# A causal mask carried by spare rows of keys and queries instead of a second matmul per diagonal block

## What was changed

The mask moves into 13 spare dimensions of each head's 32 rows. `kpad` is filled at the start with a strip of constants in those rows, tiled over all key blocks, and key loads write 19 rows instead of 32. The same dimensions of `tok` are filled with powers of two, so that turned queries times keys give a huge negative number above the diagonal. Turned queries are evicted twice for the first pass, as they are (`qtd`, for diagonal blocks) and with those rows multiplied by zero (`qta`); `qtb` is multiplied likewise. The mask matmul and `maskb` are gone. To make room `x1` takes the place of `x_res`, whose load waits for the last output of the batch element before. All orders are new.

```diff
-        x1 = sb("x1", [P, NT, D])
+        x1 = x_res
+        qtd = sb("qtd", [P, 2, T], BF16)
...
+                    else:
+                        sp.wait_ge(kpad_zero, g + 1)
                     for h in range(GH):
-                        sp.dma_start(kpad[HR * h:HR * h + HR, g, h, :],
-                                     ktall[HR * g:HR * g + HR, :]).then_inc(kpad_in[g], 16)
+                        sp.dma_start(kpad[HR * h:HR * h + HR - MASK_ROWS, g, h, :],
+                                     ktall[HR * g:HR * g + HR - MASK_ROWS, :]).then_inc(kpad_in[g], 16)
             load_x(0)
+            sp.dma_start(mask[:], masks).then_inc(mask_in, 16)
...
-                sp.wait_ge(x1_ready, FROM + b * NT)
+                sp.wait_ge(out_ready, FROM + b * NT)
                 sp.dma_start(x_res[:], of_batch(x_d, b)).then_inc(res_loaded, 16)
...
-                mm = nc.tensor.matmul(psA[:, bank, :], qta[:, g % 2, qi * P:(qi + 1) * P],
-                                      kpad[:, g, :, j * P:(j + 1) * P], start=True, stop=(j < qi))
-                if j == qi:
-                    mm = nc.tensor.matmul(psA[:, bank, :].rearrange("p (h k) -> p h k", h=GH), identb[:],
-                                          maskb[:].rearrange("p (a k) -> p a k", a=1).to_broadcast([P, GH, P]),
-                                          start=False, stop=True)
+                turned = qtd if j == qi else qta
+                mm = nc.tensor.matmul(psA[:, bank, :], turned[:, g % 2, qi * P:(qi + 1) * P],
+                                      kpad[:, g, :, j * P:(j + 1) * P], start=True, stop=True)
...
-                nc.scalar.activation(qta[:, g % 2, :], src.bitcast(BF16), copy).then_inc(qta_ready, 1)
+                nc.scalar.activation(qtd[:, g % 2, :], src.bitcast(BF16), copy).then_inc(qtd_ready, 1)
+                nc.scalar.activation(qta[:, g % 2, :], src.bitcast(BF16), ACT.Identity,
+                                     scale=not_mask).then_inc(qta_ready, 1)
...
-            def clear_keys(g):
-                nc.scalar.activation(kpad[:, g, :, :].rearrange("p h t -> p (h t)").bitcast(F32),
-                                     zero[:].to_broadcast([P, GH * T // 2]), copy).then_inc(kpad_zero, 1)
+            def set_keys(g):
+                nc.scalar.activation(kpad[:, g, :, :].rearrange("p h (n k) -> p (h n) k", k=P),
+                                     mask[:, 0:P].rearrange("p (a k) -> p a k", a=1).to_broadcast(
+                                         [P, GH * NT, P]), copy).then_inc(kpad_zero, 1)
...
+                elif t == 3:
+                    act.wait_ge(mask_in, 16)
+                    act.wait_ge(tok_zero, 1)
+                    for g in range(NG):
+                        nc.scalar.activation(tok[:, :, GH * g:GH * g + GH, HR - MASK_ROWS:],
+                                             mask[:, P:P + GH * MASK_ROWS].rearrange("p (a h r) -> p a h r", a=1, h=GH).to_broadcast(
+                                                 [P, NT, GH, MASK_ROWS]), copy).then_inc(tok_masked, 1)
+                elif t == 4:
+                    set_keys(0)
+            def first_keys(b):
+                turn_keys(b)
+                for g in range(1, NG):
+                    set_keys(g)
```

More of the change, by code:

```diff
@@ L38 @@
 NA, NQ = len(A_UNITS), len(QUADS)
+MAX_ROWS = 3
+MASK_ROWS = HR - HD - MAX_ROWS
+MASK_KEYS = 3
 NDIAG = NT
@@ L129 @@
 TENSOR_START = ordered((
-    "EEPEPEPEPEPEPEoPPKWWmmmmmmmmWmmmmmmmmmmmmmmmmmmmmmmmmmmWmmWWq"), START_STEPS)
+    "EEPEPEPEPEPEPEPoPKmmmmmmmmmWmmmmmmmmmmmmmmmmmmmmmmmmWmmmWWWWq"), START_STEPS)
 TENSOR_FIRST = ordered((
-    "Qmsssmmmsmssssmmmsvmmmsssvssmssmsssmvvsmsmssmmvmmmsssmmstsmmvmmssmssmmssmmvvmssmmmsssmmssvsssmqsvsms"
-    "smssmmmssvvmssmmssvssmmsstssmmsssmmsssmmvvvmmssQmsssmmmvssmmmsssvmmmtsssvsmmvmsmssmmsssvsssmmsqsssvv"
-    "ssmmsssmmssmvssmmmtsmssvmmsssmssssvvvssbssmmmvmmsssmbmmssmmsssmmtssmmmsssvvmmmvsmmsssmsssssEvEsPsssq"
@@ L135 @@
-    "vvvEPssEPEssPEPEsssPsssEPsPsssvsssvvvsstKtsssbvwssMMwsMMssswswsMsvsssvssMssTsMsssvsvvTMMsssssTMMvvTt"
-    "MMGbMOMwMMwwGOwGOMGOGOMTGMTTMTOGOGOMGMdMMdMOGMMOGOMMGOMMdMdMMMddNdd"), FIRST_STEPS)
-TENSOR_WHOLE = ordered((
[L138 to L142, removed]
@@ L143 @@
-TENSOR_LAST = ordered((
[L144 to L148, removed]
+    "msmsssmmmsssQmmssmvmmmssvsssmmsssmsmssmmssvsmssvmmmvmmvmssmsmmtsssmmmssmsssmmsmssmsmvvvmsssqssmmvsmm"
@@ new lines @@
+    "ssssmmsssvvmsmmssmsvsssmmssmvmsssmmtsssmmvvQmssmvmmmssssmmmvsmssmsmsmssmsmmtsmmvssmmssvssssqssmmssvv"
+    "msssmmmsvvmmssmstmssvsssmmvsssmmmsssssmmbssvmmvssmsvsmmssbmmsssvsmsssmmmvssmsmmssssmssmmssvvtsssvEvv"
+    "EPEqPEsssPEsPEsssPssEPsEssPssssPsssvvvvKttsssbMMvMwssswMswsvsssswssMssvssMvMsssvTsssssTMMsssvMvvTtTM"
+    "MGbMMOMMwMwMGwwOGOGOGOGMMTTOTTMMGOGOGMdMOGOMMGOMMGMMdOMdMdMMMMddNdd"), FIRST_STEPS)
+TENSOR_WHOLE = ordered((
+    "mssssmsssmmsssmsmsmvmmmsvssmmssssmmsmvvmQmssmsmmvmmtsmmsssmmvsssmmmsvmmsssmmsmssmmssvvssmmmsssqsvssm"
+    "msmsssmvvssmmsmsstssmsmmsvsssmQsssmmmvvmmssvmmsssmmvsssmmmsstsmsmmssvmsssmmmssvmmsssmvvssmmssqmssmsv"
+    "msssmmsmssvvmmsssmtsmmsssvsssmmmbsssmvmmsssvvmmmsssvsmmsmbsssmvmssmmsstmmsssmmsvmmsssmvsssEvssEPEsss"
+    "qvvvPEsssPEPssEPEsssPEsssPsssPsssssvvvvKtsstsbvMwMsswsssMwMssvMssswsssvsssMMsssvTMMssssTsssvvvTvMMTt"
+    "MMGbMOwMMwMGwwOGOGOMGOMTGTOTMTMMGOGMOMdMMdMGOMMGOGOGMMOMdMMdMMddNdd"), STEPS)
@@ L150 @@
+TENSOR_LAST = ordered((
+    "sssmmsssQsssmmmvmmssvsmmsssmmssssmmvssmmsvmssmssmmmssmmvsmmssmmstsmmssmvmssmmmsssvmsssmmsvvvmmmsqsvs"
+    "smmmsssmvssmmstsmmssmvmmssvsssmmsssssmmmvvsssmQmmsssvmssmsmsmmvvmsmmssstmmssmmsvsssmmsvsssmmmvssqsss"
+    "mmmvssmmsmsmsvmsssmssmmtsmmsssvsssvsssvvsmsmmssvmmsssmmbsssmmmvmmsssmmvmmssmbssmmmtsssssvsssssqvssss"
+    "vssvvsssvssssstsssvvvssstbssswssswssswsvssswsssvvvsTsssssTssvTsssssTvvvGtOGbOGwOwGwOGwTOGTTTOGOGOddG"
+    "OGOGdOGOddddd"), STEPS)
 SCALAR_START = ordered((
-    "EEEEPPEEPEEPPPKWWWWWWq"), START_STEPS, SCALAR_STEPS)
+    "EEEEPEEEPEPPPKWWWWWWq"), START_STEPS, SCALAR_STEPS)
@@ L152 @@
 SCALAR_FIRST = ordered((
-    "QsssssssssssssssssssssvsssssssssssssssssssssssqsssssssssvsssssssssssssssssvsssssQsssssssssssssssssqs"
-    "ssssssssvsssssssssssssssvbsssssssbsssssssssssssssssEssssqEEvssEEEssEssssEsssssssssvssKsbssssssssssss"
-    "sssssssssssTTsssssTvTbgpgpggTppgTTTpgpggpgpgppggppN"), FIRST_STEPS, SCALAR_STEPS)
+    "ssssssssssssssssssssssvssQsssssssssssssssssssssqsssssssvssssssssssssssssvQssssssssssssssssssssssssss"
+    "sqssssvssssssssssssssssbssvssssssssssssssssssssssbsssssEvEEqEssssEEssssEssEsssssssssvKsssbssssssssss"
@@ L156 @@
+    "ssssssssTssssssssTvTTgbpgpgpgggTTTTpppgggpppggpgppN"), FIRST_STEPS, SCALAR_STEPS)
 SCALAR_WHOLE = ordered((
-    "ssssssssssssssssssssvQssssssssssssssssssssssssqssssssvsssssssssssssssssssvsQsssssssssssssssssssssssq"
-    "ssssssssvsssssssssssssbvbsssssssssssssssssssssssssEEsssssEqssssEvEsssEsssEEsssssssssvKssbsssssssssss"
-    "sssssssssssTsssssTvTTgbpgpggTTggTppTpggppgppggppgpN"), STEPS, SCALAR_STEPS)
+    "ssssssssssssssssssssvQssssssssssssssssssssssssqsssssssvsssssssssssssQssssvssssssssssssssssssssssssqs"
@@ L160 @@
+    "ssssssssvssssssssssssbssssvsssssbssssssssssssssssEEsssEsssqEsvssEsEssEssEsssssssssssvKsbssssssssssss"
+    "sssssssssTsssssssTTvTgbpggpggTTgTppTppggpgppggpgppN"), STEPS, SCALAR_STEPS)
 SCALAR_LAST = ordered((
-    "sssssssssssQsssssssssvsssssssssssssssssssssssssqssssssssssvsssssssssssvsssssssQsssssssssssssssssssss"
-    "ssqvsssssssssssssssssssssvsssssssssbssssssssbssssssssqsssssssvsssssssssssvssssbssssssssssssssTssssTs"
-    "ssssssTsssTvgpgbgppggTTTpTgppggppggppggpp"), STEPS, SCALAR_STEPS)
+    "sssssssssQsssssssssssssssssvsssssssssssssssssssqssssssvssssssssssssssssvsssssssssQsssssssssssssssssq"
@@ L165 @@
+    "ssssssssssvssssssssssssssvsssssssssbsssssbsssssssssssqsssssssvsssssssssssvsssbssssssssssssssssssTsss"
+    "TsssTsssssTvggpbpgpggTTgTpTppggppggppggpp"), STEPS, SCALAR_STEPS)
 VECTOR_START = ordered((
-    "PPRRPPRRPPRRoPPRRzzzmmmmmmmmmmmmmmmmmmmmmmmmmmmmmmmmmmmmi"), START_STEPS)
+    "PPRRPPRRPPRRPoPRRzzzmmmmmmmmmmmmmmmmmmmmmmmmmmmmmmmmmmmmi"), START_STEPS)
 VECTOR_FIRST = ordered((
-    "mmmmmmmmmmmmmAAmmmmmmmmmmmmmmmmmtnmmmmmmAimmmmmAmmmBmmmmmmmmmmmtnmmmmmmmmmmmmtCnmmAmmmiCAmmmmmmmmmmm"
@@ L169 @@
-    "CmmmmtnAABCmmmmmmmmmmmmtmmCmmmmmmnmiCPRCPPRRPPCRPRRPPRRtntnwyMMZwMyrZawyrxXaZwMMycrZaxrxaXXMMclxcXlM"
-    "MclMMltnMMMgMwyMZwyMrwZaxyrZwagxyrZMaXggxXrcXaxlXccMlclglMggMMgMMMdMdgDDMMgffMMggMMdDMdMfDMMfdIDdDff"
+    "AAAAmmmmmmmmmmmmmmmmmmmmmmmmmmmtmmmmmmmmnmimmmmmmmmmmmmmmmmmtnmmmmBmmmAmmmmmmmmmmmmitnmmmmAmmmmmmmmt"
+    "AnmmAmmmmmmmmBmmmmCmCCmmmmmmmmmCCtiCnPRPCCPRPRRPPRRPPRRtntnMMwMyZwrywyaZZxMrwraayxXxMZMXXcMcrlaxMMXl"
+    "cMcltlnMMMMgMwMyZMwryaZwyrZawgyxxZgrMraXXgacxxXXclclclMMlggMMggMMdDgfMMgMMMMdDggfdDMMMMdfDMMfdDIdDff"
@@ L171 @@
     "dDdDff"), FIRST_STEPS)
 VECTOR_WHOLE = ordered((
-    "mmmmmmmmmmmmmmmmmmmmmmmmtmmmnmmmmmmmmmimmmmAmmAmmmAAmmmmtnmmmmmmmmmBmmmmmmmmmmmmAmmtinmAmAmmmmmmmmmt"
```

(69 more changed lines are left out.)

## The program it belongs to

```python
qk = jnp.einsum('bhtd,bhsd->bhts', xq, xk)
qk = jnp.where(causal[None, None], qk, -jnp.inf)
attn = jax.nn.softmax(qk, axis=-1) * N_EMBED ** (-0.5)
o = jnp.einsum('bhts,bhsd->bhtd', attn, xv)
...
x = x + _layernorm(attn_ref(_layernorm(x), Wq, bq, Wk, bk, Wv, bv, Wo, bo))
x = x + _layernorm(ffn_ref(_layernorm(x), w1, w2, w3))
```

## Where the time went without the edit

| quantity | before |
|---|---|
| median of three runs | 789.19 us |
| profiled execution | 788.74 us, span 786.3 us |
| TensorE busy | 718.3 us (91%) |
| VectorE busy | 638.2 us (81%) |
| ScalarE busy | 475.6 us (60%) |
| GpSimd busy | 250.5 us (32%) |
| granted TensorE clock, mean | 0.99 |

### Its profile

How to read it: one execution, slowest core, us unless ns; L and a number is a source line. 1 busy time by engine, 2 the same in 40 slices (tenths; PEclk the granted TensorE clock), 3 DMA queues, 4 the chain that set the end, 5 groups by cost and what they waited for, 6 DMA issues and landing times.

```text
span 786.3 us, 14109 instructions
## 1 busy us (share of the span) xinstructions
PE 718.3 (91%) x4663; PEld 338.7 (43%) x4714; DVE 638.2 (81%) x1389; ACT 475.6 (60%) x1030; POOL 250.5 (32%) x443
## 2 busy tenths in 40 slices
PE   4678999999988999999989999999999999999975
PEld 2423334454445344454445333455445433434444
DVE  6797988777988999886887999886988898855654
ACT  4607778666243677867342777876442678777440
POOL 3001213114367021122457220221456311213466
PEclk9899999999999999999999999999999999999989
DMA  7140000001001300001001300001000200000001
GB/s 221 29 132 1 1 1 2 1 11 31 15 1 60 103 2 1 1 0 43 15 1 40 122 1 1 1 2 41 15 1 28 81 1 2 1 1 1 1 8 48
DMA packets 19688, 20.97 MB, mean 27 GB/s; under 512 B 2720, under 2 KB 17312, under 8 KB 19616
## 3 DMA queue, kind: packets, MB, share of 16 engines
q1 hardware_dynamic: 19616, 20.06, 8.4%
HBM read 11.67 MB, written 4.19 MB: 20 GB/s over the span
## 4 chain that ended last, share of the span: by engine, by line
PE 74%; DVE 10%; ACT 6%; issue 5%; POOL 3%; another core or an unknown queue 1%; POOLq 0%; DVEq 0%; ACTq 0%
PE psF L571 16%; PE psF L548 14%; PE psA L527 14%; PE psF L626 8%; PE psA L463 5%; DVE pmax L885 4%; PE psX L597 4%; ACT probs L737 3%; PE psA L530 3%; PE psX L647 2%; PE psX L581 2%; PE psA L647 2%; POOL rt L1052 1%; PE psA L452 1%; PE psX L469 1%
## 5 line engine op out<-in xcount | busy, mean ns | idle before, releaser
L737 ACT ACTIVATE probs<-psF 128x512 f32<-128x512 f32 (+3 forms) x768 | 325.3, 496 | 120.4 <-PE psF L548 96.3
L885 DVE TENSOR_REDUCE pmax<-psA 128x4 f32<-128x512 f32 x576 | 364.0, 683 | 41.5 <-PE psA L527 29.8
L527 PE MATMUL psA<-kpad,qta 128*128 128x512 bf16 x576 | 194.1, 383 | 9.2 <-DVE pmax L885 4.9
L1083 POOL TENSOR_SCALAR_AFFINE_SELECT probs<-probs 128x512 f32<-128x512 f32 x128 | 82.2, 644 | 372.8 <-ACT probs L737 372.1
L548 PE MATMUL psF<-qtb,kpad 128*128 128x512 bf16 (+3 forms) x717 | 180.7, 324 | 7.4 <-ACT probs L737 3.7
L548 PEld LDWEIGHTS psF<-qtb,kpad 128*128 128x128 bf16 x768 | 69.6, 97 | 127.1 <-ACT probs L737 81.6
L571 PE MATMUL psF<-probs,vones 128*32 128x512 f32 (+3 forms) x1152 | 114.6, 495 | 1.1 <-ACT oT L747 0.2
L527 PEld LDWEIGHTS psA<-kpad,qta 128*128 128x128 bf16 x576 | 53.9, 97 | 95.4 <-DVE pmax L885 63.3
L1100 POOL TENSOR_TENSOR probs<-gt,probs 128x512 f16<-128x512 f32 x48 | 55.4, 1166 | 42.8 <-ACT probs L774 42.6
L1052 POOL TENSOR_TENSOR rt<-ve,neghalf 128x1 f32<-128x1 f32 (+1 forms) x104 | 61.1, 588 | 8.7
L1050 POOL TENSOR_SCALAR ve<-mv 128x1 f32<-128x1 f32 (+1 forms) x104 | 20.5, 197 | 105.9 <-DVE mv L933 68.2
(11 more groups left out here) (103 smaller groups left out, 750.4 us busy)
## 6 DMA issues: line engine op xcount, KB each, us to landing
x_pre<-in_L_attn_x SPq DMA_DIRECT2D x8, 512.0 KB, 4.8
kpad<-ktall SPq DMA_DIRECT2D x64, 64.0 KB, 2.0
x_res<-in_L_attn_x SPq DMA_DIRECT2D x4, 1024.0 KB, 7.0
out<-outb SPq DMA_DIRECT2D x32, 128.0 KB, 1.7
probs<-in_L_ffn_w SPq DMA_DIRECT2D x2, 640.0 KB, 6.7
probs<-in_L_ffn_w SPq DMA_DIRECT2D x1, 704.0 KB, 8.6
wqkv<-in_L_attn_Wq SPq DMA_DIRECT2D x1, 256.0 KB, 5.1
wo<-in_L_attn_Wo SPq DMA_DIRECT2D x1, 256.0 KB, 7.5
```

Of the source, the lines that this page charges most:

```text
L527: mm = nc.tensor.matmul(psA[:, bank, :], qta[:, g % 2, qi * P:(qi + 1) * P], kpad[:, g, :, j * P:(j + 1) * P], start=True, stop=(j < qi))
L737: nc.scalar.activation(probs[:, Q % RING, h, 0:n], psF[:, U % S_BANKS, 0:n], ACT.Exp).then_inc(exp_done, 1)
L885: nc.vector.tensor_reduce(pmax[:, qi, :, j], psA[:, max_bank(g, u, banks)[0], :].rearrange("p (h k) -> p h k", h=GH), AX.X, ALU.max).then_ ...
L1083: nc.gpsimd.affine_select(out=v, in_=v, compare_op=ALU.is_ge, fill=0.0, base=0, pattern=[[0, GH], [1, P]], channel_multiplier=-1).then_inc ...
```

## On the chip

The kernel now needs 2.0% more time.

The kernel became slower: 805.05 us (median of four runs, 804.72 to 806.29) against 789.11 us before. The ratio is 1.0196, with a 95% interval of 1.0181 to 1.021. The forecast of 768 us, and its range of 761 to 777 us, missed.

The account below looks back on a forecast made before the run. The prediction took TensorE to bound the kernel where the change acts, except at the start, where VectorE's reductions form the chain. From 789.2 us it took 26 for mask matmuls and added 5 of charges: 768 us, range 761 to 777.

Parts of the forecast that it names:

- the other 120 lie in TensorE's stream, so 26 us can go: Of 128 removed mask matmuls, 8 in the first group bring nothing; 120 in TensorE's stream save 0.22 us each, 26 us.
- busy 155 of 160 us: In attention's long stretches TensorE is busy 155.2 of 160 us, against VectorE's 136.6 and ScalarE's 107.6, so it bounds there.
- the other side: New fixed orders meet VectorE as limit, matmuls' 26 us become waits, queries delay exponentials: about 800 us; chance of slower 0.03.
- 5 us for evictions, the longer fill and lost overlap: Charges: 3 us for 16 added ScalarE query evictions, 1 us for key fill at the start, 1 us for waits on VectorE.
- The 1 us charged for the start: Key fill grows from 1.9 to about 4 us per group; three of four fall under VectorE's reductions, leaving 1 us.
- the later load of the residual costs nothing: The residual is needed only late in each batch element, so loading it later was charged nothing.

## Afterwards

### Why the prediction was wrong

The forecast was a gain of 21 us (a range of 12 to 28); measured was a loss of 16. The main cause is a line that the forecast left out of its sum: the copy of the keys into the padded tile, cut from 32 rows to 19 in each of its 64 loads. With 32 rows put back into the changed kernel it took 785.12 us instead of 805.05 us; with 19 rows put into the old kernel, and nothing else, that went from 790.09 to 809.06 us. So the cut costs 19 to 21 us (about 20 in the changed kernel, or 20.7 by the ratios to the old one in the same session; 19.0 in the old kernel).

Point by point:

- **Left out: the key loads.** They carry fewer bytes, 38 KB for 64, and the forecast gave them no term. With 19 rows the DMA share was 5.4% of 16 engines, less than one engine, at 18 GB/s, while loads were queued without a pause; with 32 rows put back the same stretch showed 20.6% and 48 GB/s, pauses between loads included. At 18 GB/s four loads of 38 KB take about 8 us (estimate: 4 x 38 / 18), and the chain shows 6.7 to 6.8 us of waiting behind the last issue. Each batch element's first maxima need just those four loads, on the path from turned keys to maxima, so TensorE waited 8.2, 4.8, 3.5 and 3.5 us, once in each batch element; with 32 rows put back only the first wait is left, at 3.1 us. With 24 rows the same piece was 2.11 us and the kernel took 787.48 us (one run): the number 19, not the smaller size, is at fault. The Trainium skill states the rule in "DMA: Bandwidth & Descriptors", section "Why a DMA increments its semaphore by 16 and not by 1": a copy is split over the largest number of engines, at most 16, that divides the size of its outermost dimension on both sides. By that rule 32 rows go over 16 engines, 24 over 12 and 19 over one. The traces of this case agree in the order: on average under one engine for 19 rows, 2.3 for 24 and 3.3 for 32, the last two with pauses between loads; the full 12 and 16 are not seen in such averages.
- **Wrong in size: "the other 120 lie in TensorE's stream, so 26 us can go".** Without the mask matmuls alone the old kernel gained 10.3 us (790.09 to 779.77). The price of one, 0.22 us in the sequence, was sound: all of them stood on the chain of the old kernel with 2.7% of its 786.3 us, 21 us. But the step from "busy 155 of 160 us" to "every microsecond removed is gained" failed. A busy TensorE here includes matmuls whose recorded durations (0.38 us) overlap, 0.22 us apart, so short stalls between them can hide in the busy time. When the mask matmuls went, waits of weight loads grew by 10.0 us for exponentials and 11.7 us for reductions. The Trainium skill has a rule on such shares in "Perfetto Trace Analysis", section "Identifying the Most-Contended Engine": matmul busy time is no measure of the distance to the limit, because matmuls are pipelined; it points to the busy time of weight loads. The trace agrees: matmuls were busy for 91% of the span before, weight loads for only 43%, and there were stalls left to grow.
- **Named as the other side, and partly true: VectorE becomes the limit and turns the gain into waits.** Shortening each reduction to half its length raised the gain of removal from 10.3 to 13.6 us. So VectorE's reductions held perhaps 3 of the 16 us that were missing, a difference not clear of the scatter of the runs; with them short, the added waits were for ScalarE's exponentials (84.2 to 99.5 us). The 800 us given for that side came near 805.05 by another road.
- **Right in sum, not shown in its parts: 5 us for evictions, the longer fill and lost overlap.** The changed kernel with 32 rows (785.12 us) stands 5.3 us above the old one without its mask matmuls (779.77 us). This difference also holds the new orders and the tile shared by x1 and x, and was not split further, so that it comes to 5 us may be chance. The 1 us charged for the start isn't seen: the first eviction of score queries comes at 61.7 us in the old kernel and in the changed one with 32 rows. The durations that the trace shows are near those assumed: a second eviction 1.02 to 1.07 us, the scaled one 1.11 to 1.17 us, a fill 3.65 us for each group.
- **Right: the later load of the residual costs nothing.** No wait of an engine for it is listed in the trace of after.

The account, in us: 790.1 before, less 10.3 for the matmuls, plus 5.3 for all else in the change but the key loads, is 785.1; plus 20 for the loads is 805. It closes because the 5.3 and the 20 are themselves differences of these runs.

### What to carry to other kernels

When a diff changes the shape of a copy, look at the number of rows and not only at the bytes: here 19 rows ran on less than one DMA engine, and with 41% fewer bytes the wait behind the last of the first four loads was 6.7 us, against 2.05 with 32 rows. If a layout leaves 19 rows to be loaded and three of them are constants, 16 rows and a separate fill of the rest would be the shape to look at; no run here shows what that takes. And before a matmul's time is counted as gain, look in the waits of the weight loads for who would stop TensorE next: a share of 97% busy gave back 10 of 26 us.

### What the runs showed of the hardware beyond that

TensorE's clock fell after the late loads, and that seems to be part of their price. In the first batch element of the changed kernel TensorE was busy for 0.18 of the 4 us before the loads of the next one landed; then its granted clock was 0.60 for 4 us, with the engine busy throughout, and 1.00 after that:

```profile
182.00:186.00 4.00, 0.18 (x1) 0.14 (x2) 0.00 (x0) 0.67 (x2) 0.00 (x0) 0.98 0.07 25
186.00:190.00 4.00, 4.00 (x16) 1.29 (x15) 1.29 (x2) 0.00 (x0) 0.00 (x0) 0.60 0.08 29
190.00:210.00 20.00, 18.41 (x116) 7.32 (x114) 16.29 (x45) 12.94 (x31) 8.44 (x20) 1.00 0.04 13
```

The same follows the next two waits (0.68 from 377.5 to 382 us, 0.65 from 561.5 to 566 us), while with loads of 32 rows the clock around these maxima was 1.00 (174 to 190, 354 to 370 and 534 to 550 us). The three dips cost about 4.6 us (estimate: 4 x 0.40 + 4.5 x 0.32 + 4.5 x 0.35). That is near what the waits leave open: the profiled executions with 19 and with 32 rows differ by 804.5 - 783.2 = 21.3 us, and their waits for loads by 20.0 - 3.1 = 16.9.

The start is another case. There the granted clock was 0.63 on average with 19 rows (37.00 to 67.20 us) and 0.72 with 32 rows (37.00 to 61.70 us), where before it was 0.93:

```profile
37.00:67.20 30.20, 24.48 (x116) 9.66 (x116) 24.29 (x45) 13.73 (x9) 0.00 (x0) 0.63 0.28 88
```

```profile
37.00:61.70 24.70, 22.03 (x114) 8.89 (x113) 23.77 (x45) 13.32 (x9) 0.00 (x0) 0.72 0.41 117
```

A late load is not the whole reason: in the old kernel without the mask matmuls, whose first maximum waited no longer than before (1.9 against 2.1 us), the clock was also at the lower of its two levels (1.2 GHz, 0.50) from 50 to 58 us. At that level a maximum took 0.55 to 0.60 us (nine in 4.97 us, thirteen in 7.78 in the chain of after), no more than the 0.60 us of a reduction in the chain before, so it cost little there: with 19 rows the first eviction of score queries came 5.5 us later than with 32 (67.2 and 61.7 us), and 5.1 us of that already lay ahead of the first maximum (40.9 and 35.8 us).
